# Order of the turns, the residual and the router's steps inside an attention slot

## The chip, the cores and the metric

The kernel runs on one core of one Trainium2 chip. The metric is the device time of one execution in microseconds (us). Each kernel is executed several times and the median is compared.

The core has five engines that run their own instruction streams in order: TensorE (PE, matrix products; its weight loads are PEld), VectorE (DVE), ScalarE (ACT), GpSimd (POOL) and SyncE (SP, which here only issues DMAs). They wait for one another through semaphores. A waiting instruction holds up everything behind it on its own engine.

## The reference

Two layers are applied to x (2 x 1024 tokens of 256 numbers) with a context of 154 rows per batch. All is float32.

```
x = x + xattn0(layernorm(x), ctx)     # 16 heads of 16
x = x + moe0(layernorm(x))            # 9 experts, best 2 by sigmoid(x @ gate.T + bias)
x = x + xattn1(layernorm(x), ctx)     # other weights, causal mask
x = x + moe1(layernorm(x))            # 8 experts, experts given as input

# moe0, the part that the change touches
scores = sigmoid(x @ gate.T + bias)
top_scores, selected = top_k(scores, 2)
top_scores = top_scores / (sum(top_scores) + 1e-20)
```

The best two experts and their order are the same before and after the sigmoid, so the kernel takes the best two of the plain products and applies the sigmoid to those two values only.

## The kernel before

The 2048 tokens are 16 tiles of 128 rows, taken two at a time: 8 units (u = 0 to 7) of 256 tokens. `attention(L)` is written once for each engine and runs as a software pipeline over **slots** k = 0 to 11. In slot k each engine works on several units in different stages:

- a = k: the scores of the unit (`scores`, 16 products on PE, L831) and their maxima (`peak`, 16 on DVE, L1460). The scores alternate between two PSUM banks, so score n waits for the maximum n-2.
- e = k-1: the turned maxima (`maxima_turned`), then the turned scores (`scores_turned`, 10 products on PE, L866 to L871) and their exponentials (`exponent` on ACT, L1162). They alternate between two banks too: turned score m waits for exponential m-2.
- p = k-2: the weighing of the values (`weigh`, two halves, L890 and L896), the sums' reciprocals on ACT (`sums_ln`, `sums_out`, L1169 and L1173), `normalise` on DVE (L1480), the output product (`output`, once for each of the two tiles, L907) and `residual` on DVE (L1486).
- r = k-4, in layer 0 only: the router. `norm2_turned` (PE, L733) turns the second norm, `x2T_out` (ACT, L1179) copies it out, `gates` (PE, L926) multiplies by the gate, and then come nine small steps on DVE: `gate` (L1505), `best` (the eight greatest, L1511), `where` (their indices, L1516, and a copy of the first two values into `mxs`, L1517), `number` (indices to float, L1521), `choose`, `count`, `add_up` (two running sums, L1544). `prefix` (PE, L935 and L936) sums over the rows of the tile; `place` (L1549), `ranks` and `rows_at` make the row numbers `idx` (L1563), with which POOL scatters the normalised rows to the experts' lists in DRAM (`scatter`, L598) one slot later.
- n = k+1: the first norm of the unit ahead is turned and multiplied into queries (`norm_turned`, `queries`), which ACT copies out (`q_full`, L1143).

POOL does the norms (`scale1` L556, `scale2` L569) and adds the output bias (`add_bo`, L537).

The order of all this in a slot is written out by hand: a list of `on(unit, step)` calls for PE and one for DVE, where a step is skipped when its unit doesn't exist. ACT and POOL have lists of their own.

Small results of PE share two PSUM places, each with one user at a time. `bD` (called last in the rows) holds the output product, the gate's product and the prefix; before each new use PE waits in `out_free` until DVE has read the one before it: `output(0)` waits for `gate`, `output(1)` waits for `residual(0)`, `prefix` waits for `residual(1)`. `bT` holds the turned norms and the queries; before each new use PE waits in `turn_free` until ACT has copied the one before it: `norm2_turned` waits for `q_full`.

After slot 11 PE multiplies the total counts out, DVE makes tables of tiles and experts from them, POOL scatters the last unit, SP loads the experts' weights and the first gathered rows, and the expert products of layer 0 begin.

In this text slot 4 is the stretch from 114.86 to 137.45 us, slot 5 ends at 158.71, slot 6 at 178.71, slot 7 at 196.30, slot 8 at 213.20, slot 9 at 226.50, slot 10 at 237.22 and slot 11 at about 244.85.

Of the kernel before, what the change touches and what calls it, by code (L numbers as in the profile page):

```python
# [19 lines left out]
P = 128  # L20
# [85 lines left out]
def program(nc, x, ctxt, pack0, pack1, w13, w2, gate, gbias, u1, u2, eidx, ewts, fbias, out):  # L106
    with ExitStack() as ctx:
# [96 lines left out]

        bofb = bk
        z = sb("z", [P, UT, E0])
        mx = sb("mx", [P, UT, 8])
        ix = sb("ix", [P, UT, 8], U32)
        mxs = sb("mxs", [P, NT, 2])
        ixf = sb("ixf", [P, UT, 2])  # L210
        oh = [sb("oh0", [P, NT, 2, E0]), sb("oh1", [P, T1, 2, E1])]
        both = sb("both", [P, UT, E0])
# [46 lines left out]
        def banks(name, n):  # L259
# [21 lines left out]
            q_bias_scaled bofb_in  # L281
            stat1 var1 lns rstds xn1 bo_added xnT_mm xnT_cp q_mm qf_in q_high q_low q_out0 q_out1 qT_in
            score_mm maxed m_high m_low mT_mm m_cp st_mm exped pv_mm ln_s recs_in oT_in y_mm resid
            stat2 var2 xn2s x2T_mm x2T_cp z_mm z_cp top_v top_i mxs_in ixf_cp onehot both_cp
            cummed prefix_mm selected ranked posf_cp idx_cp scattered0 scattered1 fb_added
            cnt_mm rt pairs_found led0 led1 tabled0 tabled1 exps wsteps
            r1 r1_mm r1_done
# [441 lines left out]
        def _(pe):  # L729
# [35 lines left out]
            def attention(L):  # L765
# [193 lines left out]
                for k in range(0, LAST):  # L959
                    n, a, e, p = (unit_at(k, lag) for lag in (-1, 0, 1, 2))  # L960
                    r = unit_at(k, 4) if L == 0 else None

                    def on(u, step, *more):
                        if u is not None:
                            step(u, *more)

                    if k == 0:
                        on(a, scores, 0)
                        on(a, scores, 1)
                        on(n, norm_turned)  # L970
                        on(0, v_projected)
                        on(a, scores, 2)
                        on(a, scores, 3)
                        on(n, queries)
                        on(a, scores, 4)
                        on(a, scores, 5)
                        on(1, v_projected)
                        on(a, scores, 6)
                        on(1, k_turned, 0)
                        on(a, scores, 7)  # L980
                        on(a, scores, 8)
                        on(1, k_turned, 3)
                        on(a, scores, 9)
                        on(a, scores, 10)
                        on(1, k_turned, 6)
                        on(a, scores, 11)
                        on(a, scores, 12)
                        on(a, scores, 13)
                        on(a, scores, 14)
                        on(a, scores, 15)  # L990
                    else:
                        on(a, scores, 0)
                        on(a, scores, 1)
                        on(e, maxima_turned)
                        on(n, norm_turned)
                        on(p, weigh, 0)
                        on(a, scores, 2)
                        on(a, scores, 3)
                        on(e, scores_turned, 0)
                        on(n, queries)  # L1000
                        on(a, scores, 4)
                        on(e, scores_turned, 1)
                        on(a, scores, 5)
                        on(r, norm2_turned)
                        on(e, scores_turned, 2)
                        on(p, weigh, 1)
                        on(a, scores, 6)
                        on(a, scores, 7)
                        on(e, scores_turned, 3)
                        on(r, gates)  # L1010
                        on(a, scores, 8)
                        on(e, scores_turned, 4)
                        on(a, scores, 9)
                        on(e, scores_turned, 5)
                        on(p, output, 0)
                        on(a, scores, 10)
                        on(e, scores_turned, 6)
                        on(a, scores, 11)
                        on(p, output, 1)
                        on(a, scores, 12)  # L1020
                        on(e, scores_turned, 7)
                        on(a, scores, 13)
                        on(r, prefix)
                        on(e, scores_turned, 8)
                        on(a, scores, 14)
                        on(e, scores_turned, 9)
                        on(a, scores, 15)
# [84 lines left out]
        def _(ac):  # L1112
            a = nc.scalar

            def attention(L):
# [127 lines left out]
                        on(e, exponent, 9)  # L1243
                if L == 0:

                    ac.wait_ge(s["mxs_in"], NU)
                    a.activation(wts[0][:], mxs[:], ACT.Exp, scale=-1.0).then_inc(s["exps"], 1)

            def ffn(L):
                def turned(i, u):  # L1250
# [42 lines left out]
        def _(dv):  # L1293
            v = nc.vector

            def inc(ins, name):
                ins.then_inc(s[name], 1)
# [97 lines left out]
            def attention(L):  # L1395
# [112 lines left out]
                def best(u):  # L1508
                    dv.wait_ge(s["z_cp"], u + 1)
                    for x in range(UT):  # L1510
                        inc(v.max(mx[:, x], z[:, x]), "top_v")  # L1511

                def where(u):
                    for x in range(UT):
                        dv.wait_ge(s["top_v"], UT * u + x + 1)
                        inc(v.max_index(ix[:, x], mx[:, x], z[:, x]), "top_i")  # L1516
                    inc(v.tensor_copy(mxs[:, UT * u:UT * (u + 1)], mx[:, :, 0:2]), "mxs_in")  # L1517

                def number(u):
                    dv.wait_ge(s["top_i"], UT * (u + 1))  # L1520
# [65 lines left out]
                for k in range(0, LAST):  # L1586
                    f, g = norms(L, k)
                    a, p = unit_at(k, 0), unit_at(k, 2)
                    r = unit_at(k, 4) if L == 0 else None

                    def on(u, step, *more):
                        if u is not None:
                            step(u, *more)

                    if k == 0:
                        on(a, peak, 0)
                        on(a, peak, 1)
                        on(f, norm1)
                        on(0, v_by_pair)
                        on(a, peak, 2)  # L1600
                        on(a, peak, 3)
                        on(a, peak, 4)
                        on(a, peak, 5)
                        on(1, v_by_pair)
                        on(a, peak, 6)
                        on(1, k_by_pair, 0)
                        on(a, peak, 7)
                        on(a, high, 0)
                        on(a, low_of, 0)
                        on(a, peak, 8)  # L1610
                        on(1, k_by_pair, 3)
                        on(a, peak, 9)
                        on(a, peak, 10)
                        on(1, k_by_pair, 6)
                        on(a, peak, 11)
                        on(a, peak, 12)
                        on(a, peak, 13)
                        on(a, peak, 14)
                        on(a, peak, 15)
                        on(a, high, 1)  # L1620
                        on(a, low_of, 1)
                    else:
                        on(a, peak, 0)
                        on(a, peak, 1)
                        on(g, stats2_of, 0)
                        on(g, stats2_of, 1)
                        on(g, aggr2)
                        on(f, norm1)
                        on(a, peak, 2)
                        on(a, peak, 3)  # L1630
                        on(a, peak, 4)
                        on(a, peak, 5)
                        on(a, peak, 6)
                        on(a, peak, 7)
                        on(a, high, 0)
                        on(a, low_of, 0)
                        on(p, normalise)
                        on(a, peak, 8)
                        on(r, gate)
                        on(r, best)  # L1640
                        on(a, peak, 9)
                        on(r, where)
                        on(r, number)
                        on(r, choose)
                        on(r, count)
                        on(r, add_up, 0)
                        on(r, add_up, 1)
                        on(p, residual, 0)
                        on(a, peak, 10)
                        on(a, peak, 11)  # L1650
                        on(p, residual, 1)
                        on(a, peak, 12)
                        on(a, peak, 13)
                        on(r, place)
                        on(r, ranks)
                        on(r, rows_at)
                        on(a, peak, 14)
                        on(a, peak, 15)
                        on(a, high, 1)
                        on(a, low_of, 1)  # L1660
# [116 lines left out]
```

## Time and profile before

| | us |
|---|---|
| median of 3 runs | 989.99 (987.61 to 991.4) |
| profiled execution | 987.18 |
| its span in the profile | 985.7 |

| engine | busy us | share of the span |
|---|---|---|
| PE | 834.0 | 85% |
| PEld | 698.5 | 71% |
| DVE | 314.7 | 32% |
| ACT | 290.0 | 29% |
| POOL | 309.5 | 31% |

The shares are means over very different stages. Attention of layer 0 takes the span from about 46 to 245 us, the experts of layer 0 follow until about 580 us, attention of layer 1 until about 800 us, and the experts of layer 1 until the end. The change touches only a part of the first of these. There it matters which wait ends last, and how that wait is passed on from slot to slot; the busy shares don't tell it.

### The profile page before, as it was taken

To read this page: it belongs to the slowest core of one execution; us is meant where nothing else is said; L and a number is where in the kernel's file an instruction comes from. 1 tells how busy PE (TensorE), PEld (TensorE's weight loads), DVE (VectorE), ACT (ScalarE), POOL (GpSimd) and SP (SyncE) were. 2 spreads that over 40 slices of the span, in tenths; PEclk is the share of its full clock that TensorE was granted. 3 is DMA by queue.
4 is the path that set the end of the run, shared out by engine and by line. 5 is a ranking of instruction groups with operands and counts; after the bars stand their busy time and mean duration, and the time that the engine had idled before them with its cause. 6 is when DMAs were issued, how large, how long until landed. Compare 5 with 4: busy or idle time off the path is not lost. (4 is left out here: it accounts for less than half of the span.)

```text
span 985.7 us, 18146 instructions
## 1 busy us (share of the span) xinstructions
PE 834.0 (85%) x6382; PEld 698.5 (71%) x6383; DVE 314.7 (32%) x905; ACT 290.0 (29%) x582; POOL 309.5 (31%) x354
## 2 busy tenths in 40 slices
PE   5388988884399999999999973889998729999996
PEld 3255666653399889999999952576775429999995
DVE  4265556723231111122121213566756100000000
ACT  2154645441021111212122120056554502222120
POOL 4442355344103220000000025846863002223232
PEclk9578999995599999999999995789999969999999
DMA  7523233011767776665666623634322186666661
GB/s 250 186 83 78 55 96 99 31 44 50 307 224 201 206 212 233 230 217 207 216 233 231 230 81 102 210 84 124 113 88 75 65 337 203 169 198 171 175 191 22
DMA packets 58348, 155.88 MB, mean 158 GB/s; under 512 B 9265, under 2 KB 43057, under 8 KB 48817
## 3 DMA queue, kind: packets, MB, share of 16 engines
q1 hardware_dynamic: 47968, 136.29, 41.7%
q0 software_dynamic: 10320, 18.79, 7.2%
q8 instruction: 37, 0.61, 0.2%
q14 instruction: 23, 0.18, 0.1%
HBM read 127.77 MB, written 27.29 MB: 157 GB/s over the span
## 5 line engine op out<-in xcount | busy, mean ns | idle before, releaser
L1062 PE MATMUL bank<-xtT,arena 128*128 128x128 f32 x2256 | 265.2, 277 | 0.0
L1062 PEld LDWEIGHTS bank<-xtT,arena 128*128 128x128 f32 x2256 | 260.2, 194 | 0.1
L1071 PE MATMUL last<-arena,hidT 128*128 (+1 forms) x848 | 193.7, 379 | 1.5 <-DVE xy L1683 0.8
L1071 PEld LDWEIGHTS last<-arena,hidT 128*128 128x128 f32 x848 | 156.3, 190 | 20.9 <-issue 2.3
L1460 DVE TENSOR_REDUCE nmax<-bank 128x2 f32<-128x308 f32 x256 | 113.0, 472 | 122.3 <-PE bank L831 96.5
L831 PE MATMUL bank<-fast 96*128 96x308 f32 x256 | 95.6, 396 | 38.1 <-DMA fast<-queries 21.2
L688 POOL DMA_DIRECT2D ffn<-xy x40 | 22.0, 549 | 289.9 <-DVE xy L1680 289.9
L1162 ACT ACTIVATE arena<-bank 128x512 f32<-128x512 f32 x160 | 92.7, 596 | 64.4 <-PE bank L866 50.9
L831 PEld LDWEIGHTS bank<-fast 96*128 96x128 f32 x256 | 49.7, 203 | 64.4 <-issue 42.6
L1255 ACT COPY xtT<-weighed 128x256 f32<-128x256 f32 x63 | 23.5, 372 | 191.7 <-PE weighed L733 191.6
L1668 DVE TENSOR_TENSOR hidT<-arena,bank 128x512 f32<-128x512 f32 x40 | 27.5, 688 | 147.1 <-PE bank L1062 147.0
L1683 DVE TENSOR_SCALAR xy<-last,wt 128x256 f32<-128x256 f32 x23 | 11.1, 484 | 175.5 <-PE last L1071 175.5
L866 PE MATMUL bank<-fast 128*128 128x256 f32 x256 | 57.3, 300 | 5.3 <-ACT arena L1162 2.9
L733 PE MATMUL weighed<-ident,xy 128*128 128x128 f32 x126 | 25.4, 285 | 39.5 <-DMA xy<-rows 39.0
L702 POOL DMA_DIRECT2D wt<-wrows x23 | 13.3, 579 | 134.8 <-issue 134.8
L866 PEld LDWEIGHTS bank<-fast 128*128 128x128 f32 x256 | 43.9, 196 | 11.7 <-ACT arena L1162 5.6
L733 PEld LDWEIGHTS weighed<-ident,xy 128*128 128x128 f32 x126 | 17.3, 145 | 47.8 <-issue 32.9
L716 POOL DMA_INDIRECT out<-xy,wt x23 | 36.6, 1592 | 45.7 <-DVE xy L1683 39.4
L907 PE MATMUL last<-pack,arena 128*128 128x256 f32 x128 | 37.4, 415 | 14.1 <-DVE X L1486 7.3
L598 POOL DMA_INDIRECT rows<-arena,idx x32 | 31.8, 994 | 51.9 <-DVE idx L1563 44.4
L1272 ACT ACTIVATE hidT<-bank 128x512 f32<-128x512 f32 x46 | 27.5, 597 | 63.5 <-PE bank L1062 63.5
L556 POOL TENSOR_SCALAR hidT<-X,mv,rstd 128x256 f32<-128x256 f32 x32 | 39.5, 1239 | 8.2 <-ACT rstd L1127 8.2
(201 smaller groups left out, 1001.1 us busy)
## 6 DMA issues: line engine op xcount, KB each, us to landing
arena<-in_w SPq DMA_DIRECT2D x40, 1408.0 KB, 6.0
arena<-in_u SPq DMA_DIRECT2D x31, 1024.0 KB, 4.9
fast<-queries SPq DMA_DIRECT2D x48, 256.0 KB, 3.9
queries<-arena SPq DMA_DIRECT2D x32, 256.0 KB, 2.1
xy<-rows SPq DMA_DIRECT2D x63, 128.0 KB, 4.9
arena<-in_w SPq DMA_DIRECT2D x9, 768.0 KB, 10.7
ffn<-xy POOLq DMA_DIRECT2D x40, 128.0 KB, 3.6
rows<-xtT SPq DMA_DIRECT2D x17, 128.0 KB, 5.6
```

What stands on the lines that cost most here:

```text
L556: g.tensor_scalar(xn[:, x], X[:, UT * u + x], mv[:, 0, x, 0:1], rstd[:, 0, x:x + 1], ALU.subtract, ALU.mult).then_inc(s["xn1"], 1)
L598: g.indirect_dma_start(xs[L], bass.IndirectOffsetOnAxis(ap=at.bitcast(U32), axis=0), xn2[:, U % 2, x, :], None).then_inc(s[f"scattered{U % ...
L716: g.indirect_dma_start(orows, bass.IndirectOffsetOnAxis(ap=wt[:, u, 1:2].bitcast(U32), axis=0), yt[:, u, :], None, compute_op=ALU.add).the ...
L733: return t.transpose(dst, src, ident[0:n, 0:n])
L831: m = t.matmul(dst, qT[0:PK, U % 3, j, x * P:(x + 1) * P], kblk[0:PK, u // UB, j].rearrange("p h c -> p (h c)"), start=True, stop=not more)
L866: i = t.matmul(dst, kblk[:, b, m, k, 0:P], qT[:, U % 3, m, :], start=True, stop=not more)
L907: m = t.matmul(bD[:, D:2 * D], oT[:, a, x * P:(x + 1) * P], wo[:, a, :], start=a == 0, stop=a == 1)
L1062: m = t.matmul(dst, w[:, k, n * P:(n + 1) * P], xtT[:, u, k, :], start=k == 0, stop=k == KC - 1)
L1071: m = t.matmul(mY[:, 0:D], hidT[:, u, c * P:(c + 1) * P], arena[:, bass.ds(e * SW[L] + c * D, D)], start=c == 0, stop=c == nk - 1)
L1162: a.activation(probs[:, u % 2, m], bE[(ME * U + m) % 2][:], ACT.Exp).then_inc(s["exped"], 1)
L1272: a.activation(hidT[:, u, j * 4 * P:(j + 1) * 4 * P], mG[3 * u + j][:], ACT.Gelu).then_inc(s["acted"], 1)
L1460: inc(v.tensor_reduce(nmax[:, x, HP * j:HP * (j + 1)], src, AX.X, ALU.max, negate=True), "maxed")
```

## The change

Three things are changed. On PE, in slots with k > 0, `norm2_turned` comes after `scores_turned(e, 2)` instead of before it. On DVE, `gate` comes before `normalise`, `residual(0)` comes right after `peak(9)` and ahead of `where`, and `peak(10)`, `peak(11)` and `residual(1)` come in between and ahead of the router's later steps. The best values `mx` get a place for each of the 16 tiles, so they are no longer copied to `mxs`, and ACT's exponential of the weights reads them there with a stride and waits for `top_v`.

```
-        mx = sb("mx", [P, UT, 8])
+        mx = sb("mx", [P, NT, 8])
-        mxs = sb("mxs", [P, NT, 2])
...
+                        on(e, scores_turned, 2)
                         on(r, norm2_turned)
-                        on(e, scores_turned, 2)
                         on(p, weigh, 1)
...
-                    ac.wait_ge(s["mxs_in"], NU)
-                    a.activation(wts[0][:], mxs[:], ACT.Exp, scale=-1.0).then_inc(s["exps"], 1)
+                    ac.wait_ge(s["top_v"], NT)
+                    a.activation(wts[0][:], mx[:, :, 0:2], ACT.Exp, scale=-1.0).then_inc(s["exps"], 1)
...
-                        inc(v.max(mx[:, x], z[:, x]), "top_v")
+                        inc(v.max(mx[:, UT * u + x], z[:, x]), "top_v")
...
-                        inc(v.max_index(ix[:, x], mx[:, x], z[:, x]), "top_i")
-                    inc(v.tensor_copy(mxs[:, UT * u:UT * (u + 1)], mx[:, :, 0:2]), "mxs_in")
+                        inc(v.max_index(ix[:, x], mx[:, UT * u + x], z[:, x]), "top_i")
...
                         on(a, low_of, 0)
+                        on(r, gate)
                         on(p, normalise)
                         on(a, peak, 8)
-                        on(r, gate)
                         on(r, best)
                         on(a, peak, 9)
+                        on(p, residual, 0)
                         on(r, where)
+                        on(a, peak, 10)
                         on(r, number)
                         on(r, choose)
                         on(r, count)
+                        on(a, peak, 11)
+                        on(p, residual, 1)
                         on(r, add_up, 0)
                         on(r, add_up, 1)
-                        on(p, residual, 0)
-                        on(a, peak, 10)
-                        on(a, peak, 11)
-                        on(p, residual, 1)
                         on(a, peak, 12)
                         on(a, peak, 13)
                         on(r, place)
```

## Rows read from the trace of the kernel before

**Rows 1.** Windows (slots 4, 6): length; busy PE, PEld, DVE, ACT, POOL; PEclk; DMA share, GB/s.
```profile
114.86:137.45 22.59, 19.39 (x175) 14.48 (x175) 13.95 (x49) 11.09 (x20) 8.47 (x8) 0.92 0.23 59
...
158.71:178.71 20.00, 17.97 (x175) 13.12 (x175) 11.72 (x45) 11.09 (x20) 8.29 (x9) 1.00 0.30 93
```

**Rows 2.** Timeline, slot 6, around norm2_turned: start, length, engine, line, idle before.
```profile
164.56 0.84 ACT L1143 ACTIVATE hidT<-bank,pack 128x256 f32<-128x256 f32 x2 [1.18 <-PE bank L816]
...
165.54 0.63 PE L733 MATMUL bank<-ident,arena 128*128 128x128 f32 x4 [0.55 <-ACT hidT L1143]
...
165.93 0.48 PE L866 MATMUL bank<-fast 128*128 128x256 f32 x2
```

**Rows 3.** Timeline, slot 6, from low_of to place, on DVE and PE.
```profile
170.35 0.17 DVE L1473 TENSOR_TENSOR arena<-nmax,arena 128x16 fp32r<-128x16 f32 x1
170.44 0.68 DVE L1480 TENSOR_TENSOR arena<-weighed,arena 128x512 f32<-128x512 f32 x1
...
171.04 0.47 DVE L1460 TENSOR_REDUCE nmax<-bank 128x2 f32<-128x308 f32 x1
...
171.43 0.17 DVE L1505 TENSOR_TENSOR z<-last,gb 128x18 f32<-128x18 f32 x1
...
171.74 1.10 PE L907 MATMUL last<-pack,arena 128*128 128x256 f32 x4 [0.50 <-DVE z L1505]
...
172.16 0.08 DVE L1516 MATCH_VALUE_LOAD ix<-mx,z 128x8 f32 x1
...
172.44 0.15 DVE L1517 COPY mxs<-mx 128x4 f32<-128x4 f32 x1
...
173.21 0.44 DVE L1544 TENSOR_TENSOR cum<-cum,both 128x9 f32<-128x9 f32 x2
...
173.59 0.42 DVE L1486 TENSOR_TENSOR X<-X,last 128x256 f32<-128x256 f32 x1
...
174.06 1.13 PE L907 MATMUL last<-pack,arena 128*128 128x256 f32 x4 [0.70 <-DVE X L1486]
...
175.23 0.42 DVE L1486 TENSOR_TENSOR X<-X,last 128x256 f32<-128x256 f32 x1 [0.45 <-PE last L907]
...
175.80 0.37 PE L935 MATMUL last<-both,ustrict 128*128 128x18 f32 x2
...
176.43 0.19 DVE L1549 TENSOR_TENSOR sel<-oh,last 128x36 f32<-128x36 f32 x1
```

**Rows 4.** Timeline, slots 4 and 5: the copy beside POOL's addition, and place.
```profile
128.78 1.28 POOL L537 TENSOR_TENSOR X<-X,pack 128x512 f32<-128x512 f32 x1
...
128.88 1.20 DVE L1517 COPY mxs<-mx 128x4 f32<-128x4 f32 x1
...
135.16 0.19 DVE L1549 TENSOR_TENSOR sel<-oh,last 128x36 f32<-128x36 f32 x1 [0.16 <-PE last L936]
...
149.10 0.46 DVE L1473 TENSOR_TENSOR arena<-nmax,arena 128x16 fp32r<-128x16 f32 x1
...
151.48 1.19 DVE L1517 COPY mxs<-mx 128x4 f32<-128x4 f32 x1
```

**Rows 5.** Timeline, slot 8: turned score 2 and the exponential it waits for.
```profile
201.22 1.09 ACT L1162 ACTIVATE arena<-bank 128x512 f32<-128x512 f32 x2 [2.32 <-PE bank L866]
...
201.87 0.51 PE L866 MATMUL bank<-fast 128*128 128x256 f32 x2
```

**Rows 6.** Timeline, slots 9 to 11: a cast, output 1, the scatter, the last norm's turn.
```profile
221.55 0.43 DVE L1521 CAST ixf<-ix 128x4 f32<-128x4 uint32 x1
...
223.31 1.74 PE L907 MATMUL last<-pack,arena 128*128 128x256 f32 x4 [1.16 <-DVE X L1486]
...
228.30 1.06 POOL L598 DMA_INDIRECT rows<-arena,idx  x1 [6.35 <-DVE idx L1563]
...
237.22 1.12 PE L733 MATMUL bank<-ident,arena 128*128 128x128 f32 x4 [4.02 <-POOL arena L569]
```

**Rows 7.** Timeline, the first work of PE for the experts of layer 0.
```profile
262.64 0.66 PE L733 MATMUL weighed<-ident,xy 128*128 128x128 f32 x2 [17.83 <-DMA xy<-rows]
```

More of the change, by code:

```diff
@@ L283, in program @@
             score_mm maxed m_high m_low mT_mm m_cp st_mm exped pv_mm ln_s recs_in oT_in y_mm resid
-            stat2 var2 xn2s x2T_mm x2T_cp z_mm z_cp top_v top_i mxs_in ixf_cp onehot both_cp
+            stat2 var2 xn2s x2T_mm x2T_cp z_mm z_cp top_v top_i ixf_cp onehot both_cp
             cummed prefix_mm selected ranked posf_cp idx_cp scattered0 scattered1 fb_added
```

## Prediction

> **What bounds the kernel now.** The change acts only where a router unit exists, in layer 0's slots 4 to 11. Without a router unit (slots 1 to 3 and all of layer 1) both new lists give the old order: normalise, peak 8, peak 9, residual 0, peak 10, peak 11, residual 1. So I asked for windows by slot first, then read the timelines of single slots for the waits that end last. A full slot lasts 22.59 us (slot 4) or 20.00 us (slot 6), with PE busy for 19.39 and 17.97 us [rows 1]: PE is nearly the bound, and each gap of PE counts unless something else is then late. In the middle of a slot PE's gaps are the shared place `bD`: PE waits 0.50 us for `gate` before output 0, and 0.70 us for residual 0 before output 1 [rows 3]. DVE comes to residual 0 late, since nine router steps stand ahead of it. In the first half PE waits 0.55 us in front of norm2_turned, for ACT's copies of the queries [rows 2]. In slots 9 to 11 the chain is another: idx, POOL's scatter, POOL's norm behind the scatter, and the turn for which PE waits 4.02 us [rows 6]. It ends in the first rows for the experts, for which PE waits 17.83 us [rows 7]; counts, tables, scatter and weight loads ahead of it all hang on slot 11, so I take a shift of slot 11 as a shift of the whole rest.
>
> **The change part by part.** I work slot 6 out in full and carry it over.
>
> *The turn one product later (slots 4, 5, 6).* norm2_turned starts at 165.54, 0.14 after ACT's queries end at 165.40, and turned score 2 at 165.93 [rows 2]. Turned score 2 doesn't need the queries' copy, and its exponential (0 of this unit) is long done. Put first, it runs in the 0.55 us gap: it is 0.48 us long and its engine is free for the next after some 0.4, as all the rows around it. The turn starts at 165.54 as before and the second weighing follows it 0.39 later, at the time at which turned score 2 starts now. Gain 0.39 us a slot, three slots. ACT's copy `x2T_out` keeps its time, and so do the exponential behind it, rstd and POOL's norms queued behind these. In slot 7 there are no queries to wait for: 0.
>
> *The same in slot 8.* Here turned score 2 starts at 201.87, just behind exponential 0 (two exponentials from 201.22 take 1.09, so the first ends near 201.8) [rows 5]. The turn now fills that wait. Moved behind, it follows turned score 2 and its 0.39 us [rows 2] land on the path with a little for the hand-over: a loss of 0.43 us. x2T_out, the exponential and rstd behind it on ACT's queue come as much later; the gates use x2T two steps later, so I cost that at 0.
>
> *DVE's order, slot 6.* From [rows 3]. Now normalise starts at 170.44. New: gate 170.44 to 170.61 (the gate's product is ready then, an estimate from the PE rows around it), normalise 170.53 to 171.21 (DVE's instructions without a wait start 0.08 before the last one ends). Output 0 follows normalise by 0.11: 171.32 instead of 171.74. Its result comes 1.17 after the start (174.06 to 175.23). Peak 8 (0.47), best and peak 9 end at 172.14, so DVE waits and takes residual 0 at 172.49 to 172.91 instead of 173.59 to 174.01. Output 1 starts at 173.0, as soon as PE is through score 11, instead of 174.06: 1.06 earlier, and its result comes at 174.17. DVE meanwhile does where, peak 10, number, choose, count and peak 11. The router's steps take from 172.16 to 173.21, 1.05 us, less the copy's 0.12 net, and the two peaks 0.43 each net: DVE is at 174.5. Score 13 waits for peak 11 here: about 174.6. Residual 1 runs to 174.85 and the two sums (0.44) to 175.21. So prefix starts at 175.30 instead of 175.80: it now waits for the sums, which stand behind residual 1. place starts 0.63 behind prefix, at 175.93, and DVE is free at 175.99. **Of the 1.06 us that output 1 gains, 0.50 is left at prefix**, and the rest of the slot (scores 14, 15, last maxima, next slot's first turn) moves with it. Bounds for this term: 1.06, were PE the only bound; 0.12, were DVE always full and only the copy saved. 0.50 for slots 6 and 7.
>
> *The copy and slots 4 and 5.* The copy takes 0.15 in slot 6, but 1.20 and 1.19 in slots 4 and 5 [rows 3, 4]: there it starts at 128.88, just after POOL's addition (128.78 to 130.06), and ends at 130.08, as that addition does. Its removal gives the slots 1.05 us more. Slot 6's new order is carried over by the start of the copy (172.44 in slot 6, 151.48 in slot 5, 128.88 in slot 4). Slot 5: place starts now about 3.99 us behind the copy's start, as in slot 6, plus the copy's excess of 1.04, at 156.5; then at 175.93 less 20.96 less the turn's 0.39, at 154.6: 1.9 us earlier. Slot 4, where output 1 also fell into a stretch at a lower granted clock (0.92 over the slot, against 1.00 [rows 1]): at 175.93 less 43.56 less 0.39, at 132.0, instead of 135.16 [rows 4]: 3.15. Against this stand two collisions with POOL. `number`, a cast, falls inside POOL's addition in both slots; it took 0.43 once instead of 0.17 [rows 6], and at worst waits for the addition's end. I take 0.4 (0 to 0.5). And low_of took 0.46 beside POOL's norms in slot 5 against 0.17 in slot 6 [rows 4, 3]; coming 0.39 earlier it, or the cast ahead of it, may wait again: 0.2 (0 to 0.39). Left: 2.55 and 1.3 us.
>
> The Trainium skill ("SBUF — State Buffer", Who interferes with whom) says that a DVE `copy` or `cast` from SBUF to SBUF can enter a mode that needs the port pair that DVE shares with GpSimd, and that the one that comes second waits for the whole instruction of the other. By that rule the copy rows agree, and `number` would wait to the end of the addition: the upper 0.5 in both slots, so 5.35 instead of 5.55 in the sum below.
>
> *Slot 8, DVE's part.* No peaks here, and normalise waits for the reciprocals, so less is won than in slot 6: between 0 and 0.50, taken 0.16. With the loss of 0.43: -0.27.
>
> *Slot 9.* Output 1 starts at 223.31 after 1.16 us of waiting for residual 0, and takes 1.74 us at the lower level of the clock, against 1.13 [rows 6, 3]; residual 1 follows. Residual 0 needs only output 0, so it and output 1 come about 0.76 earlier; behind residual 1 now stand the two sums, 0.36 net. Gain 0.46 (0 to 1.5; the upper end has output 1 and prefix at full clock). It goes to idx, the scatter at 228.30 and the turn at 237.22.
>
> *Slots 10 and 11.* Slot 10 waits for POOL, so the copy is free there; in slot 11 it stands in the chain: 0.12 net. ACT's exponential of the weights with a stride is one instruction with idle time behind it: 0.
>
> **Sum:** 2.55 + 1.3 + (0.39 + 0.50) + 0.50 - 0.27 + 0.46 + 0.12 = 5.55 us.
>
> **The rivals** to the forecast (A, a gain of 3.5 to 7 us).
>
> *B. The gain is lost at the slot's end.* Prefix earlier helps only if the next slot can start: its scores need the queries' DMA, its first weighing the last exponential. For it: queries arrive by a chain through ACT, POOL and two DMAs. Against it: in slot 6 that chain starts with ACT at 164.56, over 12 us ahead of the slot's end. Were only the copy's 2.1 us and slots 9 and 11 to count, the gain would be 2.7 less the 0.43 of slot 8: 2.3 us, 987.7. It decides where the next slot's first score starts on one of these instead of on the maxima.
>
> *C. More.* Slot 9 and slot 4 keep the full clock throughout and the collisions with POOL cost nothing: 1.2 in the collisions and 1.0 in slot 9 more, a gain of 7.75 us, 982.2. For it: fewer gaps of PE.
>
> *D. Slower: the clock falls where it didn't.* The granted clock is 0.92 in slot 4 and 1.00 in slot 6 [rows 1]; a product of the same kind takes 1.74 instead of 1.13 at the lower level [rows 6, 3]. The new order puts a fresh wait in front of turned score 2 in slot 8 and of prefix everywhere. If slot 7 or 8 and a quarter of its neighbour ran at the lower level, PE's 17.97 busy us [rows 1] would grow by half and more, 12 us in all with that quarter. It tips the sign by 0.5% from 10.5 us on, a little over one slot. 984.4 + 12 = 996.4. Against it: gaps get shorter in slots 4 to 6, and the fresh ones (0.3 to 0.6 us) are shorter than those of 1.16 us now.
>
> *E. DVE's order makes PE late.* With residual 1 at the head of DVE's queue, place, ranks and the late peaks wait behind a result of PE. If outputs take the slow 1.74, prefix waits for both in turn: 0.55 late in each of slots 6 and 7. This needs D's clock, so it is inside D.
>
> **How the numbers follow.** The profiled execution took 987.18, of which 985.7 is the span; by it the changed kernel's would take 981.6. The median of the runs is 989.99, 2.8 more. Both kernels are compared by medians, so I take 989.99 - 5.55 = 984.4. Chances: A 0.55, B 0.2, C 0.2, D and E 0.05. A change of 0.5% (4.95 us) is about what a measurement of this kernel can tell from none. A's 3.5 to 7 straddles it, a little over half of it above (0.3 of the 0.55); with C that makes 0.5 faster; the rest of A and B are within 0.5%, 0.45; slower 0.05. Range: from C's 982.2 less 1.3 for the spread of the runs, 981.0, to B's 987.7 plus as much, 989.0.
>
> **What the profile would show.** The copy's rows gone; PE's wait for L1486 before output 1 down from 0.70 to under 0.2 in slot 6; before prefix a wait for L1544 of about 0.3 in its place; turned score 2 ahead of the turn, with no wait of 0.55 in slots 4 to 6 but 0.6 in front of it in slot 8; slots 4, 5, 6, 7 of about 20.0, 20.0, 19.1, 17.1 us; first work for the experts at 257.1. From there on all lengths the same. It is wrong if the slots don't shorten though the waits go (B), or if PEclk falls below 0.9 in slots 5 to 7 (D).

## The result, and the profile after

The changed kernel took 978.8 us (median of 6, 975.75 to 981.07) beside 988.9 us for the kernel before (median of 6, 984.4 to 991.4): ratio 0.990, 95% interval 0.9871 to 0.993. That is 10 us, where 5.55 were forecast, and below the range's lower end of 981.0. Two later comparisons of the same two kernels gave 0.9898 (0.9862 to 0.9934) and 0.9951 (0.9923 to 0.9978), or 9.1 and 6.3 us between the medians (two executions of the kernel before, each over 1.5% above its fastest, are left out of the last one). So the medians differ by 6 to 10 us, each time by more than the forecast, and the first comparison stood at the upper end. The interval of the third reaches from 2.2 to 7.6 us and doesn't exclude 5.55. Weighted by their intervals, the three give a ratio of about 0.992, or 7.9 us.

The profiled execution took 975.75 us, with a span of 974.3, 11.4 us less than the first trace of before. Windows of the changed kernel, slots 4 to 9 (length; busy us of PE, PEld, DVE, ACT, POOL; PEclk; DMA), which answer to [rows 1]:

```profile
111.53:131.27 19.74, 18.30 (x175) 13.19 (x175) 12.73 (x48) 11.08 (x20) 8.48 (x8) 1.00 0.25 68
131.27:151.00 19.73, 18.31 (x174) 13.19 (x174) 12.74 (x48) 11.09 (x20) 12.23 (x12) 1.00 0.33 95
151.00:170.36 19.36, 18.30 (x175) 13.19 (x175) 11.52 (x44) 11.08 (x20) 8.29 (x9) 1.00 0.33 97
170.36:187.54 17.18, 15.44 (x161) 10.93 (x161) 11.52 (x44) 9.76 (x17) 6.41 (x7) 1.00 0.08 31
187.54:203.06 15.52, 13.16 (x146) 8.91 (x146) 5.23 (x27) 9.55 (x17) 5.80 (x7) 1.00 0.10 36
203.06:216.20 13.14, 10.64 (x120) 6.35 (x121) 3.06 (x16) 2.21 (x5) 6.28 (x6) 0.85 0.10 41
```

Slots 4 to 7 are shorter by 2.85, 1.53, 0.64 and 0.41 us than in the first trace of before, 5.43 in all; 2.55, 1.3, 0.89 and 0.50 were forecast, 5.24. Against this one trace the forecast looks good. But 3.3 us of the 11.4 lie ahead of slot 4, where nothing was changed (slot 2 lasted 17.04 us instead of 19.68), 1.3 between slot 8 and the experts' first work, and 1.9 in the experts of layer 0 (the rest of the program gave 0.6 back). So the question was what the first trace of before stands for.

Timeline of the changed kernel in slot 6, answering to [rows 3] (start, length, engine, line, idle before):

```profile
162.19 0.37 DVE L1468 CAST arena<-nmax 128x16 fp32r<-128x16 f32 x1
...
162.60 0.18 DVE L1472 TENSOR_TENSOR arena<-nmax,arena 128x16 fp32r<-128x16 f32 x1
...
163.51 1.13 PE L906 MATMUL last<-pack,arena 128*128 128x256 f32 x4 [0.22 <-DVE arena L1479]
...
164.68 0.42 DVE L1485 TENSOR_TENSOR X<-X,last 128x256 f32<-128x256 f32 x1 [0.31 <-PE last L906]
...
165.16 1.13 PE L906 MATMUL last<-pack,arena 128*128 128x256 f32 x4
...
166.73 0.41 PE L830 MATMUL bank<-fast 96*128 96x308 f32 x1
...
167.41 0.40 PE L934 MATMUL last<-both,ustrict 128*128 128x18 f32 x2 [0.27 <-DVE cum L1542]
...
168.07 0.19 DVE L1547 TENSOR_TENSOR sel<-oh,last 128x36 f32<-128x36 f32 x1
```

Count from the slot's first turn (151.00 now, 158.71 before). Output 1 comes at 14.16 instead of 15.35, 1.19 earlier, and no longer waits for residual 0 at all. prefix comes at 16.41 instead of 17.09, 0.68 earlier, and waits 0.27 us for the sums: output 1's gain shrinks on the way to prefix, as forecast.

### The profile page after: what moved, and what is told of

Read it like the earlier page. It is cut to its first block and busy times, and to the rows that moved or that the text cites. A ratio compares the mean times of both kernels' runs of the same rounds, so it can differ in the third digit from the quotient of the medians.

```text
span 974.3 us, 18138 instructions
## 1 busy us (share of the span) xinstructions
PE 827.4 (85%) x6382; PEld 694.7 (71%) x6383; DVE 312.1 (32%) x897; ACT 289.6 (30%) x582; POOL 309.3 (32%) x354
## 5 line engine op out<-in xcount | busy, mean ns | idle before, releaser
L701 POOL DMA_DIRECT2D wt<-wrows x23 | 13.3, 579 | 134.6 <-issue 134.6
## 6 DMA issues: line engine op xcount, KB each, us to landing
arena<-in_w SPq DMA_DIRECT2D x9, 768.0 KB, 10.7
```

## The experiments

The slots' lengths were read from each trace in the same way: slots 4 to 7 from one turn of the maxima to the next, slot 8 up to the first weighing of the last unit, slot 9 up to the next turn of the second norm.

| kernel | slots 4, 5, 6, 7 (us) | sum | slots 8, 9 | clock in 4, 5, 6; 9 |
|---|---|---|---|---|
| before, 1st trace | 22.59, 21.26, 20.00, 17.59 | 81.44 | 16.90, 13.30 | 0.92, 1.00, 1.00; 0.89 |
| before, 2nd | 21.28, 22.75, 22.70, 17.58 | 84.31 | 15.32, 13.64 | 1.00, 0.90, 0.87; 0.80 |
| before, 3rd | 23.72, 25.37, 20.00, 17.59 | 86.68 | 15.35, 13.65 | 0.84, 0.75, 1.00; 0.85 |
| changed, 1st | 19.74, 19.73, 19.36, 17.18 | 76.01 | 15.52, 13.14 | 1.00, 1.00, 1.00; 0.85 |
| changed, 2nd | 19.73, 19.73, 19.35, 17.19 | 76.00 | 15.52, 14.77 | 1.00, 1.00, 1.00; 0.74 |
| changed, 3rd | 19.74, 19.72, 19.36, 17.17 | 75.99 | 15.53, 14.76 | 1.00, 1.00, 1.00; 0.74 |
| copy alone gone | 23.65, 25.37, 20.00, 17.58 | 86.60 | 15.33, 13.63 | 0.84, 0.75, 1.00; 0.85 |
| turn alone | 23.71, 25.33, 19.97, 17.79 | 86.80 | 15.77, 13.65 | 0.83, 0.75, 1.00; 0.83 |
| DVE order alone | 20.19, 20.19, 19.46, 17.04 | 76.88 | 16.64, 11.79 | 1.00, 1.00, 1.00; 1.00 |
| changed, turn put back | 19.68, 19.74, 19.39, 16.97 | 75.78 | 15.09, 11.79 | 1.00, 1.00, 1.00; 1.00 |
| new order in 4, 5 only | 20.19, 20.18, 20.01, 17.59 | 77.97 | 15.33, 13.94 | 1.00, 1.00, 1.00; 0.78 |
| old order in 4, 5 only | 22.50, 21.20, 19.35, 17.17 | 80.22 | 15.52, 12.96 | 0.85, 1.00, 1.00; 0.87 |
| before, filler in 4, 5 | 21.30, 21.27, 20.00, 17.58 | 80.15 | 15.33, 13.50 | 1.00, 1.00, 1.00; 0.83 |

**The parts of the change, one at a time.** The theories: *steps*, each wait removed is worth its own length, and the rest of the 10 us is chance; and *clock*, the granted clock is what the forecast missed.

Without the copy, nothing moved (`mxs` gone, `mx` by tile, as in the diff of the change):

> The kernel before without the copy of the best values, nothing else moved. Step theory (each wait removed is worth its own length): in slots 4 and 5 the copy that takes 1.20 and 1.19 us beside POOL's addition goes, 1.05 us each, and 0.12 us in each of slots 6, 7 and 11: 2.5 us faster. Clock rival (shorter gaps of PE keep the granted clock up elsewhere, and this is what the forecast missed): slot 4 also keeps the clock at 1.00 and gains 2 us or more by itself, so 4 us or more.

Measured: 987.06 us against 985.15, ratio 1.0034 (0.9993 to 1.0075). Both theories miss: there is no gain. Set beside the third trace of before, which has the same clock in every slot, each slot is the same to 0.1 us. The trace says why:

```profile
128.26 1.28 POOL L536 TENSOR_TENSOR X<-X,pack 128x512 f32<-128x512 f32 x1
128.28 0.16 DVE L1515 FIND_INDEX8 ix<-mx,z 128x8 uint32<-128x9 f32 x1
128.48 1.08 DVE L1519 CAST ixf<-ix 128x4 f32<-128x4 uint32 x1
```

The next instruction, the cast of `number`, now starts beside POOL's addition and lasts 1.08 us, to 129.56, where the addition ends at 129.54. The 1.05 us that the copy seemed to cost belong to whichever copy or cast comes first in that time.

The turn alone:

```
+                        on(e, scores_turned, 2)
                         on(r, norm2_turned)
-                        on(e, scores_turned, 2)
```

> The kernel before with norm2_turned behind turned score 2, nothing else moved. Step theory: slots 4, 5, 6 are shorter by 0.39 us each, slot 7 by nothing, slot 8 is longer by 0.43 us: 0.7 us faster, no more than the measurement can tell. Clock rival: the wait of 0.55 us closed in slots 4 to 6 keeps the clock, 2 us or more. Slower theory: the fresh wait in slot 8 costs the clock there, and the kernel is 1 us or more slower.

Measured: 987.66 us, ratio 1.0024 (0.9966 to 1.0082). Slots 4 to 6 don't gain the 0.39 each, slot 7 loses 0.20, and slot 8 is at 15.77 against 15.35 at the same clock. Neither the 2 us of the clock rival nor the 1 us of the slower theory can be told from none by this interval; the slots show no sign of either.

DVE's order alone (the DVE part of the diff, with the copy kept in `where`):

> The kernel before with the new order on DVE, the copy kept behind where, norm2_turned left. Step theory: output 1 starts a good microsecond earlier, prefix 0.4 us earlier, in slots 6 and 7; in slots 4 and 5 the copy still waits for POOL's addition but now behind residual 0, so PE goes on and only prefix waits: 1.5 us each; slots 8 and 9 together 0.6: 4.4 us faster. Rival (the copy is what counts in slots 4 and 5): 2 us.

Measured: 982.44 us, ratio 0.9978 (0.9941 to 1.0015), against a forecast of 4.4 us (0.9955). The time alone decides nothing; the trace does: the clock stays at 1.00 in slots 4 to 7, unlike in the two kernels with the old order, and they last 76.88 us. In slot 8 the clock fell even so (0.90, 16.64 us). The copy is worth 0.5 us in each of slots 4 and 5 once the new order stands (20.19 against 19.7), though nothing without it.

The changed kernel with the turn put back:

```
+                        on(r, norm2_turned)
                         on(e, scores_turned, 2)
-                        on(r, norm2_turned)
```

> The changed kernel with norm2_turned put back before turned score 2. Step theory: it loses the 1.2 us of slots 4 to 6 and gets back 0.4 us in slot 8, so it is 0.8 us slower than the changed kernel, 9 us faster than the kernel before by the measured difference or 4.8 us by the forecast's sum. Clock rival: slower than the changed kernel by 2 us or more.

Measured: 975.93 us, ratio 0.9924 (0.9882 to 0.9966). It is not slower than the changed kernel: slots 4 to 7 take 75.78 us against 76.0, and slot 8 15.09 against 15.52. The turn, as changed, costs 0.65 us in these five slots and gains nothing.

**Is it chance?** The changed kernel again, and later a third time; the kernel before a second and a third time:

> The changed kernel once more, word for word. Theory of the clock in slots 4 and 5 (the kernel before lets the granted clock fall there, in stretches of varying length, and the new order on DVE never does): slots 4 and 5 at 1.00 again, 19.7 us each, slots 4 to 7 together 76.0 us; 0.75 to 1.2% faster than the kernel before. Chance theory (the first comparison had luck outside the changed slots): about 0.55% faster, the forecast's 5.55 us.

> The changed kernel a third time, beside the kernels of this set. Slots 4 to 7 at clock 1.00 and 76.0 us together once more; 0.9 to 1.1% faster than the kernel before.

> The kernel before once more, word for word, for its slots. Theory of the clock in slots 4 and 5: the clock falls in one of these slots or both, by another length each time; slots 4 and 5 together last between 43.3 us (no fall: 22.0 and 21.3) and 49 us (both, as in the two kernels with the old order on DVE). Chance theory: 43.85 us, as in the first trace.

> The kernel before a third time. As for the second: slots 4 and 5 together anywhere from 43.3 to 49 us by the theory of the clock, 43.85 us by the chance theory, while slots 6 and 7 stay at 20.0 and 17.6 us at clock 1.00.

Measured: 981.38 against 990.48 us (0.9898) and 981.76 against 988.32 (0.9951), the latter half of what was expected; the two further executions of before took 987.75 and 990.04. The changed kernel's slots 4 to 7 are the same to 0.02 us in three traces. The kernel before has three different sets, with a low clock somewhere in slots 4 to 6 each time; in the second trace slots 5 and 6 paid, which I hadn't expected of slot 6. Windows of the third trace, slots 4 and 5:

```profile
112.13:135.85 23.72, 20.39 (x174) 15.63 (x175) 14.03 (x49) 11.09 (x20) 9.25 (x9) 0.84 0.21 56
135.85:161.22 25.37, 23.50 (x175) 16.49 (x174) 13.92 (x49) 11.10 (x20) 11.48 (x11) 0.75 0.26 74
```

The same instructions keep PE busy for 20.39 and 23.50 us instead of 18. In slots 1 to 3, in contrast, both kernels have short and long sets (slot 2 at 17.04 and at 19.7 us in both), so the 3.3 us ahead of slot 4 in the first pair of traces were chance.

Where do the falls begin? Six traces have the old order in slots 4 and 5 (three of before, and those of the copy alone gone, the turn alone, and the old order in 4, 5 only). Each of them has at least one fall in slots 4 to 6, nine in all, and every one of these begins while PE waits for DVE ahead of an output product or within 2 us of that product's start. None of the eleven traces with the new order or with the filler in slots 4 and 5 (the filler comes further down) has a fall in slots 4 to 6. The length of a wait doesn't decide it alone, for the second trace of before has the same wait in slot 4 without a fall:

```profile
129.88 1.13 PE L907 MATMUL last<-pack,arena 128*128 128x256 f32 x4 [1.66 <-DVE X L1486]
```

**Which slots?** The new order in slots 4 and 5 only, on the kernel before, and the old order in slots 4 and 5 only, on the changed one:

```
+                        if k in (4, 5):
+                            on(a, low_of, 0)
+                            on(r, gate)
+                            on(p, normalise)
...
+                        else:
                             on(a, low_of, 0)
                             on(p, normalise)
                             on(a, peak, 8)
...
```

> The kernel before (copy and turn as they were) with the new order on DVE in slots 4 and 5 alone. Theory of the clock in slots 4 and 5: these two slots are where it falls, so they drop to 20.2 us each at clock 1.00, while slots 6 and 7 stay at 20.0 and 17.6; 4 to 7 us faster than the kernel before. Step theory alone: 3 us. If the new order in slots 6 to 9 were what counts: 1 us or less.

> The changed kernel with the old order on DVE in slots 4 and 5 alone (without the copy). Theory of the clock in slots 4 and 5: the clock falls there again, slots 4 and 5 last 42 to 49 us together instead of 39.5, and 5 us or more of the change's 10 are gone. Step theory: 1.8 us are gone, since without the copy the old order costs only 0.9 us in each slot.

Measured: 985.01 against 990.48 us, ratio 0.9941 (0.9915 to 0.9967), 5.5 us; and 986.62 against 987.8 us, ratio 0.999 (0.9962 to 1.0018). The order in two slots gives more than half of the whole gain, and more than the 2.2 us that two slots are shorter at a full clock (21.3 to 20.19 each); its interval begins at 3.3 us. Putting the old order back in two slots takes nearly all of the gain. Its trace shows slot 4 at 0.85 and 22.50 us. Step theory allowed 1.8 us for the latter, and that was too little: slot 5 of the same trace, at a full clock, is 1.5 us longer than in the changed kernel (21.20 against 19.73), so the steps alone are worth 2.9 us in two slots.

**The waits or the clock?** The kernel before with useless turns in PE's waits, which leaves the waits for DVE as they are:

```
+                def filler(u, n):
+                    turn_free()
+                    for _ in range(n):
+                        transpose(bT[:, 0:P], ident[:])
...
+                        on(r if k in (4, 5) else None, filler, 5)
                         on(p, output, 0)
...
+                        on(r if k in (4, 5) else None, filler, 10)
                         on(p, output, 1)
```

> The kernel before with 5 turns of the identity ahead of output 0 and 10 ahead of output 1 in slots 4 and 5, into a place that nobody reads: they lie in PE's waits for DVE and do no useful work. Theory of the clock in slots 4 and 5: the waits stay as long as before, but the granted clock stays at 1.00, so slots 4 and 5 last 22.0 and 21.3 us in every execution, and the kernel is 3 us or more faster than before. Rival (it is the waits that count, not the clock): the same time or a little slower.

Measured: 984.19 against 987.8 us, ratio 0.9963 (0.9937 to 0.9989). Windows of slots 4 and 5, and output 1 in slot 4 with the ten turns ahead of it:

```profile
111.98:133.28 21.30, 19.63 (x190) 14.74 (x190) 13.85 (x49) 11.10 (x20) 8.49 (x8) 1.00 0.23 63
133.28:154.55 21.27, 19.62 (x190) 14.73 (x190) 13.84 (x49) 11.10 (x20) 12.25 (x12) 1.00 0.30 88
```

```profile
126.78 1.26 PE L733 MATMUL bank<-ident 128*128 128x128 f32 x10
128.62 1.13 PE L907 MATMUL last<-pack,arena 128*128 128x256 f32 x4 [0.58 <-DVE X L1493]
```

The output products still wait for DVE, the useful products are the same, and the kernel is 3.6 us faster. The lengths at a full clock were costed too high (22.0 for slot 4, which took 21.30). Output 1 takes 1.13 us where the third trace of before has

```profile
128.76 2.08 PE L907 MATMUL last<-pack,arena 128*128 128x256 f32 x4 [1.67 <-DVE X L1486]
```

So the rest of the gain is a fall of the clock that the old order brought about, by PE's idle time around the output products (0.79 and 1.67 us in one slot), and that the new order avoids (0.54 us and none in slot 4). The Trainium skill ("TensorE: Matmul & The Clock Gate", HAM oscillation) describes falls of the clock in a loop in which TensorE waits for DMA between short bursts of products; here the waits are for DVE. That a gap filled with useless work holds the clock is shown here by the rows above, which are of one execution, and by the times of twelve.

**Slots 8 and 9.** Two improvements that the first experiments pointed to: the turn behind turned score 2 only where queries are copied out, and on top of it the sums ahead of residual 1 in slots without peaks.

```
-                        on(r, norm2_turned)
+                        on(r if n is None else None, norm2_turned)
                         on(e, scores_turned, 2)
+                        on(r if n is not None else None, norm2_turned)
```

```
+                        if a is None:
+                            on(r, add_up, 0)
+                            on(r, add_up, 1)
                         on(p, residual, 1)
```

> The changed kernel with norm2_turned behind turned score 2 only in slots 4 to 6, where queries are copied out, and before it from slot 7 on. Step theory: slot 8 is 0.43 us shorter (15.1 instead of 15.5), slots 4 to 7 as in the changed kernel; 0.4 us faster in all, which only the slot's length can show. Rival: slot 9 keeps the full clock as in the kernel with the whole swap undone, and gains 1.3 us more.

> As the one with the swap in slots 4 to 6 only, and in slots without peaks (8 to 11) the two running sums come before residual 1 again, so that prefix waits for residual 1 alone and not for the sums behind it. Step theory: slot 8 another 0.36 us shorter, slot 9 as much, to be seen in prefix's wait; 1.1 us faster than the changed kernel. Rival: prefix earlier doesn't shorten slot 8, since the exponentials end it.

> The kernel with the swap in slots 4 to 6 only and the sums before residual 1 in slots without peaks, again, to be set beside the changed kernel on the same chip. Step theory: slot 8 at 14.9 us against 15.5, slot 9 0.3 us shorter at the same clock: 0.6 to 1 us faster than the changed kernel, below what the comparison can tell.

Measured: slot 8 at 15.10 us and slot 7 at 16.98 with the first, slot 8 at 14.92 with both (half of the 0.36 expected). Times: 0.9912 (0.9878 to 0.9945) for the first; 0.9882 (0.9844 to 0.992) and 0.9918 (0.9887 to 0.9948) for both, beside 0.9898 and 0.9951 for the changed kernel on the same chips. Their intervals overlap with the changed kernel's: the slots show the gain, the times can't tell it. The rival of the first came true in its trace:

```profile
203.17:214.96 11.79, 9.30 (x121) 5.46 (x121) 3.06 (x16) 2.21 (x5) 6.28 (x6) 1.00 0.11 45
```

Slot 9 keeps the full clock there, as with the whole turn put back, while it is low in all three traces of the changed kernel. Not all of this is gained, since slot 10, which waits for POOL, then took 11.87 and 11.60 us instead of 10.7 to 10.9. With the sums moved as well, slot 9 is at 12.38 (0.90) and 13.65 us (0.79) again. Whether the turn in slot 8 decides on the clock in slot 9 or chance does stays open.

Then the filler carried over to slots 9 to 11, where the clock is low in most traces (on top of the last version; 6, 4 and 4 turns in slot 9, 3 and 10 in slots 10 and 11, 16 ahead of the last norm's turn):

> The kernel with the swap in slots 4 to 6 only and the sums before residual 1 in slots without peaks, and with turns of the identity that nobody reads in PE's waits of slots 9 to 11 (6 and 4 ahead of the outputs and 4 ahead of prefix in slot 9; 3 ahead of the gates and 10 ahead of prefix in slots 10 and 11; 16 ahead of the last norm's turn). Clock theory carried over: the granted clock stays above 0.50 there, slot 9 lasts 11.6 us, gates, turn and prefix of slots 10 and 11 take half as long, 2 to 3 us faster than without them. Rival: at the lower level the turns are longer than the waits and delay the chain, the same or slower.

Measured: 975.4 us against 988.32, ratio 0.9873 (0.9834 to 0.9912), clear of the changed kernel's 0.9951 (0.9923 to 0.9978) on the same chip, where the version without filler stood at 979.57 (0.9918, 0.9887 to 0.9948). The intervals of the two overlap slightly, but five of its six executions lie below all twelve of the version without filler. Windows of slots 8 to 11 with the stretch to the experts' first work:

```profile
187.35:202.26 14.91, 13.13 (x146) 8.90 (x146) 5.27 (x27) 9.44 (x17) 5.81 (x7) 1.00 0.10 37
202.26:213.88 11.62, 10.85 (x134) 7.00 (x135) 3.09 (x16) 2.21 (x5) 6.29 (x6) 1.00 0.12 47
213.88:224.60 10.72, 5.58 (x47) 4.87 (x47) 4.00 (x24) 1.08 (x3) 6.39 (x6) 1.00 0.12 49
224.60:249.46 24.86, 6.52 (x32) 5.92 (x32) 9.71 (x44) 2.30 (x4) 7.90 (x8) 0.53 0.73 282
```

Slot 9 takes 11.62 us instead of 12.38 and 13.65 in the two traces without filler: here too the clock was the matter. Slot 10 stays at 10.72 though its clock is now 1.00, so in it PE's speed counts for nothing beside the chain through POOL. From slot 9 to the experts' first work the filler is worth 1.3 and 2.6 us beside these two traces, of the 4.2 between the medians; what the rest is isn't shown. The ratio is the lowest of the study, though not clear of that of the version without filler.

## Why the prediction was wrong, by its own steps

**What bounds it**: right where it was tested. Layer 1 is untouched, and the slots' ends follow PE. With that rival B is out: in slot 6 prefix comes 0.68 us earlier and the slot is 0.64 shorter.

**The turn one product later, 0.39 us in slots 4 to 6**: wrong, 0. The second weighing does start earlier, by 0.24 us in slot 6, but the cast of `high` then runs into POOL's norm: 0.37 us instead of the usual 0.17, and low_of ends 11.78 us after the slot's start where it ended 11.81 before. The cast ends at 162.56, POOL's norm at 162.53. I had this collision in the text as a deduction of 0.2 for slots 4 and 5; in slot 6 too it took the whole. Slot 7 was costed at 0 and loses 0.2.

**The same in slot 8, -0.43**: right, 15.52 against 15.09 with the turn put back.

**DVE's order in slot 6, 0.50**: nearly right, 0.65 with the turn's part taken out (0.68 less 0.03), or 0.61 by the slot's length with the turn put back (19.39). Prefix waits for the sums and score 13 for peak 11, as worked out. In slot 7 it is 0.62 (17.59 to 16.97).

**Slots 4 and 5, 2.55 and 1.3**: right in the trace it was made against (2.85 and 1.53), wrong as a term. At a full clock on both sides slots 4 and 5 each go from 21.3 to 19.7, by 1.54. The 3.15 for slot 4 counted the fall of the clock in this one execution as if it came every time with that length. And the copy's 1.05 was put down to the copy, while the first experiment shows that the cast inherits it. What removes it is that `number` comes behind residual 0 and no longer in front of it: in the changed kernel's slot 4 it starts 0.18 us before POOL's addition ends and lasts 0.20, to 0.02 behind that end, so the 0.4 deducted for it didn't come either.

**Slot 8's order, 0.16**: 0.26 (15.35 to 15.09). **Slot 9, 0.46**: not to be told from the clock, which gives it anything from 13.1 to 14.8 us in the changed kernel and 13.3 to 13.7 before. With DVE's new order and a full clock it takes 11.79 (three traces); before has none at a full clock. **The copy in slot 11, 0.12**: 0. The cast of `number` waits for the index to be written, and the copy ran inside that wait: from `gate` to the cast it is 0.83 us in both.

**The sum.** At a full clock the change is worth 80.15 - 76.00 = 4.15 us in slots 4 to 7. The three traces of before average 84.14 there, so the falls that it avoids are worth 4.0 us more. From slot 8 to the experts' first work it went from 65.4 to 65.9 on average of three. Together 7.7 us, 0.78%, beside measured gains of 1.0, 1.0 and 0.5%, or 7.9 us for the three together. Rival C forecast 7.75, but for other reasons (a full clock in slot 9, which the changed kernel never had, among them), so that it comes near is luck. The step that failed is the one from the trace to the median: I read the clock of 0.92 in slot 4 as a property of the slot, with the execution that I had as the measure, and gave the clock a part only as a rival towards slower. In the other two traces of before it cost 3 and 5 us more than in that one. The rival that named it (D) held the right mechanism with the wrong sign. Its price was too low as well: the 1.74 us of [rows 6] were only in part at the lower level, at which the same product takes 2.06 to 2.08.

Open: why the falls in the kernel before differ so much from one execution to the next (in slot 4 it fell in two of three traces, for some 3 us or some 13), and what part of the 10 us in the first comparison is luck in slots 1 to 3 and in the experts. Attention of layer 1, which is the same in both kernels, varies as well: from its first turn to the experts' first work the third trace of the changed kernel took 215.6 us, the other five traces of the two kernels 211.2 to 212.4.

## What to carry to other kernels

Before a wait of TensorE is costed at its own length, ask what the granted clock does around it, and ask it of several executions: one trace of before showed 3.4 us of low clock in slots 4 to 6, another 20. The spread of the times alone doesn't say where: the kernel before ran from 979 to 994 us, but the changed one, whose slots 4 to 7 never varied, still from 976 to 987. When a slow instruction lasts exactly to the end of another engine's, its removal gives the wait to the next of its kind; move the work out of that time instead. A wait of TensorE that can't be removed can be filled with products that nobody reads, where the wait is longer than they are; this paid twice here.

## What the runs showed of the hardware that was not expected

A cast of 128x4 elements on DVE, 0.17 us alone, took 1.08 us beside a POOL addition of 1.28 and ended 0.02 us after it; the copy before it had done the same. Five turns of 128x128 in a gap of 0.79 us (0.71 us of work) and ten in one of 1.67 (1.26) kept the clock at 1.00 over two slots in which it otherwise fell to as little as 0.84 and 0.75, and were worth 3.6 us. In another kernel, between 3 and 16 turns in each gap held it at 1.00 even in slot 10, where PE is busy for half of the time with them; in slot 11, behind a wait of 3.94 us with nothing in it, they didn't (0.53 from there to the experts' first work). And waits of the same length, 1.66 and 1.67 us, brought a fall in one execution and none in another.
